# Two attention layers and two feed-forward layers on one core: halved expert copies, moved sums and normalisations, a reordered attention start

## The diff under test

Six things change. The transposed adjacency and the adjacency are summed by TensorE in its accumulator, with the identity as one operand, and VectorE's two sums go away. For the first three batches GpSimd normalises instead of VectorE. The copies of the down weights are made in halves, the first once the first half of the gate product is done (not in the last slot), and the group read in place is multiplied last. Sixteen products of the identity are put on TensorE after the fifth scatter has landed. In attention's first steps the probabilities come before the experts' sums, two normalisations come one step later, and the third batch's transposition moves from step 1 to step 8. The loads of the last layer's weights wait for all eight gathers rather than four.

```diff
-        TOKENS_AT = {0: 1, 1: 2, 9: 3}
+        TOKENS_AT = {0: 1, 8: 2, 9: 3}
...
-            sp.wait_ge(S["yg_in3"], 16)
+            sp.wait_ge(S["yg_in7"], 16)
...
-                inv_std(2 * b, 2).then_inc(S["rstd_ok"], 1)
+                ins = inv_std(2 * b, 2)
+                if b == B - 1:
+                    ins.then_inc(S["rstd_ok"], 1)
+                else:
+                    link(pool, "pool_step", n, ins)
+                    for t in (2 * b, 2 * b + 1):
+                        pool.tensor_scalar(ln_sb[:, t, :], x_sb[:, t, :], mv[:, t, 0:1], rstd[:, t:t + 1],
+                                           ALU.subtract, ALU.mult).then_inc(S["ln_ok"], 1)
...
-                                        in_=ln_sb[:, t, :], in_offset=None).then_inc(S["scat_out"], 16)
+                                        in_=ln_sb[:, t, :], in_offset=None).then_inc(S["scat_mid" if t == T - 4 else "scat_out"], 16)
...
+            def stage_halves(buffer, s, w):                       # ScalarE
+                weights = w[:, bass.ds(fourth[s], 1)].rearrange("p a c i -> p (a c i)")
+                act.wait_ge(S["gate_half"], s + 2)
+                act.copy(wst[buffer][2][0][:, 0:512], weights[:, 0:512])
+                act.wait_ge(S["gate_ps"], s + 2)
+                act.copy(wst[buffer][2][0][:, 512:1024], weights[:, 512:1024]).then_inc(S["wst3_ok"], 1)
...
-                    if b and r == 8:
-                        normalize(b - 1)
...
-                    link(dve, "dve_step", n, dve.tensor_tensor(asum[:, i, :], ps[adjT_bank(b)][:, i * N:(i + 1) * N], adj[:, t, :], ALU.add))
-                for i in range(2):
-                    t = 2 * b + i
-                    dve.scalar_tensor_tensor(out=x_sb[:, t, :], in0=asum[:, i, :], scalar=gam[:, 3:4],
+                    dve.scalar_tensor_tensor(out=x_sb[:, t, :], in0=ps[adjT_bank(b)][:, i * N:(i + 1) * N], scalar=gam[:, 3:4],
                                              in1=x_sb[:, t, :], op0=ALU.mult, op1=ALU.add).then_inc(S["x1_ok"], 1)
...
+            def stage_halves(buffer, s, w):                       # VectorE
+                for h, done in enumerate(("gate_half", "gate_ps")):
+                    dve.wait_ge(S[done], s + 2)
+                    at = slice(512 * h, 512 * h + 512)
+                    for k in (1, 2):
+                        weights = w[:, bass.ds(expert[s, k], 1)].rearrange("p a c i -> p (a c i)")
+                        parts = wst[buffer][k - 1]
+                        ins = dve.tensor_copy(parts[h] if len(parts) == 2 else parts[0][:, at], weights[:, at])
+                ins.then_inc(S["wst_ok"], 1)
...
                 if s == SLOTS - 1:
                     dve.wait_ge(S["up_ps"], SLOTS)
+                    stage(s % 2, s, down_sb)
                 else:
-                    dve.wait_ge(S["gate_ps"], s + 2)
-                stage(s % 2, s, down_sb)
+                    stage_halves(s % 2, s, down_sb)
...
+                    if b == 0:
+                        dve.wait_ge(S["x2_ok"], t + 1)
+                        ins = dve.bn_stats(stats[:, t, :], x_sb[:, t, :])
...
                     maxima(s)
+                if s >= 1:
+                    probabilities(s - 1)
                 if s < 2:
                     add_experts(s + 2)
-                if s >= 1:
-                    probabilities(s - 1)
-                if s in (1, 2):
-                    normalize_batch(s + 1)
+                if s in (2, 3):
+                    normalize_batch(s)
...
                 for i in range(2):
+                    pe.matmul(ps[adjT_bank(b)][:, i * N:(i + 1) * N], ident[:, :], adj[:, 2 * b + i, :], start=True, stop=False,
+                              skip_group_check=True)
                     for j in range(2):
-                        mm = pe.transpose(ps[adjT_bank(b)][:, i * N + j * P:i * N + (j + 1) * P],
-                                          adj[:, 2 * b + j, i * P:(i + 1) * P], ident[:, :])
-                mm.then_inc(S["adjT_ps"], 1)
+                        mm = pe.matmul(ps[adjT_bank(b)][:, i * N + j * P:i * N + (j + 1) * P],
+                                       adj[:, 2 * b + j, i * P:(i + 1) * P], ident[:, :], start=False, stop=(j == 1),
+                                       skip_group_check=True)
+                mm.then_inc(S["asum_ps"], 1)
...
-                    pe.matmul(out[0:BR], tokens[:, c * P:c * P + BR], w[:, bass.ds(e, 1), c, :].rearrange("p a i -> p (a i)"),
-                              start=first, stop=last)
                     for k in range(1, PER):
                         rows = slice(k * BR, (k + 1) * BR)
-                        mm = pe.matmul(out[rows], tokens[:, c * P + k * BR:c * P + (k + 1) * BR], staged(k, c, chunks),
-                                       start=first, stop=last)
+                        pe.matmul(out[rows], tokens[:, c * P + k * BR:c * P + (k + 1) * BR], staged(k, c, chunks),
+                                  start=first, stop=last)
+                    mm = pe.matmul(out[0:BR], tokens[:, c * P:c * P + BR], w[:, bass.ds(e, 1), c, :].rearrange("p a i -> p (a i)"),
+                                   start=first, stop=last)
+                    if done == "gate_ps" and first:
+                        mm.then_inc(S["gate_half"], 1)
...
+            pe.wait_ge(S["scat_mid"], 16)
+            for _ in range(16):
+                pe.matmul(ps[0][:, 0:P], ident[:, :], ident[:, :], start=True, stop=True)
             before = None
             tokens_in(0)
```

More of the change, by code:

```diff
@@ L74, in program @@
         left = big[:, 22528:23040].rearrange("p (b m) -> p b m", b=2)
-        asum = big[:, 23040:23552].rearrange("p (b m) -> p b m", b=2)
         ctx_sb = big[:, 23552:24064].rearrange("p (t d) -> p t d", t=T)
@@ L196, in program @@
             sim_ps sim_ok sig_ok kvrT_ps kvrT_ok a_ps a_ok wkr_zero wrT_ps wrT_ok fold_ps fold_ok woT_ps woT_ok m_ps m_ok
-            gam_ok adj_ok adjT_ps stat_ok base_ok x1_ok stat1_ok rstd_ok ln_ok
-            lnT_ps lnT_ok logit_ps route_ok onehot_ok rank_ps pos_ok slot_ok scat_out
-            xs_in0 xs_in1 xs_in2 xsT_ps xsT_ok gate_ps up_ps silu_ok hid_ok hidT_ps hidT_ok y_ps ys_ok wst_ok wst3_ok counts_ok ys_out0 ys_out1
+            gam_ok adj_ok asum_ps stat_ok base_ok x1_ok stat1_ok rstd_ok ln_ok
+            lnT_ps lnT_ok logit_ps route_ok onehot_ok rank_ps pos_ok slot_ok scat_out scat_mid
+            xs_in0 xs_in1 xs_in2 xsT_ps xsT_ok gate_half gate_ps up_ps silu_ok hid_ok hidT_ps hidT_ok y_ps ys_ok wst_ok wst3_ok counts_ok ys_out0 ys_out1
             yg_in0 yg_in1 yg_in2 yg_in3 yg_in4 yg_in5 yg_in6 yg_in7 rope_q_in stat2_ok rstd2_ok ln2_ok ln2T_ps ln2T_ok
@@ L294, in _ @@
                 sp.dma_start(rope_sb[row:row + count, :, chunk, :], rope_v[at:at + count, :, j, :]).then_inc(S["rope_q_in"], 16)
-            sp.wait_ge(S["scat_out"], 16 * T)
+            sp.wait_ge(S["scat_mid"], 16)
+            sp.wait_ge(S["scat_out"], 16 * (T - 1))
             def slot_in(j, s):
@@ L557, in stage_down @@
                     act.wait_ge(S["up_ps"], SLOTS)
+                    stage(s % 2, s, down_sb)
                 else:
-                    act.wait_ge(S["gate_ps"], s + 2)
-                stage(s % 2, s, down_sb)
+                    stage_halves(s % 2, s, down_sb)
             act.wait_ge(S["slot_ok"], 1)
@@ L567, in _ @@
             stage_up(0)
-            act.wait_ge(S["scat_out"], 16 * T)
+            act.wait_ge(S["scat_mid"], 16)
+            act.wait_ge(S["scat_out"], 16 * (T - 1))
             tokens_T(0)
@@ L750, in new_x @@
             def new_x(b):
-                dve.wait_ge(S["adjT_ps"], b + 1)
+                dve.wait_ge(S["asum_ps"], b + 1)
                 dve.wait_ge(S["base_ok"], 2 * b + 2)
                 dve.wait_ge(S["gam_ok"], 2)
-                dve.wait_ge(S["adj_ok"], 2 * b + 2)
                 for i in range(2):
                     t = 2 * b + i
-                    link(dve, "dve_step", n, dve.tensor_tensor(asum[:, i, :], ps[adjT_bank(b)][:, i * N:(i + 1) * N], adj[:, t, :], ALU.add))
-                for i in range(2):
-                    t = 2 * b + i
-                    dve.scalar_tensor_tensor(out=x_sb[:, t, :], in0=asum[:, i, :], scalar=gam[:, 3:4],
+                    dve.scalar_tensor_tensor(out=x_sb[:, t, :], in0=ps[adjT_bank(b)][:, i * N:(i + 1) * N], scalar=gam[:, 3:4],
                                              in1=x_sb[:, t, :], op0=ALU.mult, op1=ALU.add).then_inc(S["x1_ok"], 1)
@@ L768, in normalize @@
             def normalize(b):
-                dve.wait_ge(S["rstd_ok"], b + 1)
+                dve.wait_ge(S["rstd_ok"], 1)
                 for t in (2 * b, 2 * b + 1):
@@ L816, in _ @@
             dve.tensor_scalar(slot_e[:, :], slot_f[:, :], float(E - 1), None, ALU.min).then_inc(S["slot_ok"], 1)
-            dve.wait_ge(S["scat_out"], 16 * T)
+            dve.wait_ge(S["scat_mid"], 16)
+            dve.wait_ge(S["scat_out"], 16 * (T - 1))
             expert = {}
@@ L884, in add_experts @@
```

(10 more changed lines are left out.)

## The computation

```python
# x: (4, 256, 256), ctx: (4, 256, 64)
# 1. a graph attention: similarity, the 76 largest of each row kept, symmetrised
sim = einsum('bhnd,bhmd->bnm', Q, K) / (sqrt(d) * H)
threshold = top_k(sim, 76)[0][:, :, -1:]
A = sigmoid(sim) * (sim >= threshold)
A = (A + swapaxes(A, -1, -2)) * 0.5
x = x + (1 - g) * layernorm(x) + g * A            # g = sigmoid(gamma_raw)
# 2. a mixture of 8 experts, one expert for each token
h = layernorm(x); route = sigmoid(h @ router_w); e = argmax(route)
x = x + max(route) * ((silu(h @ gate_w[e]) * (h @ up_w[e])) @ down_w[e])
# 3. latent cross attention: 16 heads, rotary embedding, softmax over 256 keys
x = x + attention(layernorm(x), ctx)
# 4. a feed-forward layer with weights rounded to -1, 0, 1 and quantised rows
x = x + qlinear(silu(qlinear(layernorm(x), w_gate)) * qlinear(layernorm(x), w_up), w_down)
```

## Baseline

| | before |
|---|---|
| median of three runs | 490.05 us |
| profiled execution, its span | 488.47 us, 486.6 us |
| mean granted TensorE clock | 0.943 |
| busy: TensorE, VectorE, ScalarE, GpSimd | 85%, 73%, 56%, 31% |
| chain that ended last: TensorE, VectorE | 65%, 22% |

### Its profile

The page is one execution under the profiler, slowest core; times in us unless marked ns, Lnnn a source line. Parts: engine busy times, 40 slices in busy tenths (PEclk is TensorE's granted clock), DMA queues, the critical chain, the costliest instruction groups (busy, mean ns, idle before and its releaser), DMA issues.

```text
span 486.6 us, 8452 instructions
## 1 busy us (share of the span) xinstructions
PE 412.3 (85%) x2828; PEld 274.9 (56%) x2832; DVE 355.3 (73%) x857; ACT 273.6 (56%) x675; POOL 150.7 (31%) x276
## 2 busy tenths in 40 slices
PE   5878952307999988879999999999999999889984
PEld 2466632202443334667777777777777767667742
DVE  3999998404777743797888788888888884658775
ACT  4466720213777751146866666766666765558874
POOL 4977340160000006543443234443334440101100
PEclk9999975556999999999999999999999999999989
DMA  7983549861111103700000000000000000000001
GB/s 205 326 221 106 205 156 374 267 188 42 31 37 45 34 24 110 247 0 2 1 1 1 2 0 1 1 2 1 1 0 2 1 0 3 1 0 1 22 23 44
DMA packets 32649, 33.21 MB, mean 68 GB/s; under 512 B 10592, under 2 KB 27488, under 8 KB 32352
## 3 DMA queue, kind: packets, MB, share of 16 engines
q1 hardware_dynamic: 31840, 30.59, 19.9%
q0 software_dynamic: 768, 2.10, 1.3%
HBM read 27.96 MB, written 4.72 MB: 67 GB/s over the span
## 4 chain that ended last, share of the span: by engine, by line
PE 65%; DVE 22%; issue 4%; ACT 3%; DMA 3%; POOL 2%; SPq 0%; DVEq 0%; ACTq 0%; POOLq 0%
PE psum L1263 17%; PE psum L1198 11%; PE psum L1286 6%; PE psum L1275 6%; DVE big L733 6%; PE psum L1308 6%; PE psum L1332 6%; PE psum L1296 5%; DVE m L726 5%; PE psum L1402 2%; POOL moe_in L391 1%; DVE big L907 1%; PE psum L1223 1%; ACT big L670 1%; DVE stats L707 1%
## 5 line engine op out<-in xcount | busy, mean ns | idle before, releaser
L1263 PE MATMUL psum<-lnT,a_all 128*128 128x256 f32 x384 | 91.2, 387 | 0.7 <-ACT lnT L591 0.7
L907 DVE TENSOR_TENSOR big<-psum,rope_sb 128x768 f32<-128x768 f32 x64 | 58.3, 953 | 36.4 <-PE psum L1263 36.4
L1263 PEld LDWEIGHTS psum<-lnT,a_all 128*128 128x128 f32 x384 | 70.4, 190 | 20.8 <-issue 11.5
L408 POOL TENSOR_TENSOR big<-big 64x512 f32<-64x512 f32 x31 | 39.3, 1266 | 118.2 <-DVE big L907 112.8
L608 ACT ACTIVATE ln_sb<-psum,nmax 128x256 f32<-128x256 f32 x128 | 60.2, 481 | 17.2 <-DVE nmax L915 17.2
L924 DVE TENSOR_SCALAR ln_sb<-ln_sb,rsum 128x256 f32<-128x256 f32 x128 | 61.3, 538 | 1.1
L620 ACT COPY big<-psum 128x512 f32<-128x512 f32 x64 | 34.4, 589 | 48.3 <-PE psum L1296 48.3
L832 DVE COPY wst<-big 128x1024 f32 x45 | 30.1, 692 | 29.8 <-PE psum L1202 16.6
L915 DVE TENSOR_REDUCE nmax<-psum 128x2 f32<-128x512 f32 x64 | 41.2, 686 | 8.3 <-PE psum L1286 8.0
L538 ACT COPY ln<-big 128x1024 f32 x30 | 31.3, 1048 | 24.5 <-PE psum L1202 16.7
L409 POOL TENSOR_TENSOR big<-big 64x512 f32<-64x512 f32 x31 | 39.5, 1274 | 1.8
(11 more groups left out here) (200 smaller groups left out, 872.2 us busy)
## 6 DMA issues: line engine op xcount, KB each, us to landing
big<-in_L_ffn_gate_w_dram SPq DMA_DIRECT2D x1, 4096.0 KB, 15.7
big<-in_L_ffn_up_w_dram SPq DMA_DIRECT2D x1, 4096.0 KB, 14.5
big<-in_L_ffn_down_w_dram SPq DMA_DIRECT2D x2, 2048.0 KB, 9.0
big<-in_L_xattn_Wq_dram SPq DMA_DIRECT2D x1, 2048.0 KB, 11.7
big<-in_L_xattn_Wo_dram SPq DMA_DIRECT2D x1, 2048.0 KB, 10.4
big<-in_L_xattn_w_kc_q_dram SPq DMA_DIRECT2D x1, 1536.0 KB, 16.7
moe_in<-zero SPq DMA_DIRECT2D x1, 1280.0 KB, 6.0
ln_sb<-moe_in SPq DMA_DIRECT2D x10, 128.0 KB, 2.2
```

Source lines behind the costliest of these rows:

```text
L907: ins = dve.tensor_tensor(prod[:, s % 2, at, :], q, rope_sb[:, k], ALU.mult)
L1263: mm = pe.matmul(ps[bank + j // 2][:, (j % 2) * N:(j % 2 + 1) * N], a_all[:, p, c, at:at + P], lnT[:, c, b * N:(b + 1) * N], start=(c == 0 ...
```

## Timing with the edit

New time over old: 0.985, so faster.

The changed kernel takes 482.96 us (median of four runs, 482.81 to 483.39), beside 490.37 us of the kernel before on the same chip: a ratio of 0.985, with a 95% interval of 0.9824 to 0.9877. In a second measurement it took 482.92 us (six runs, 481.46 to 484.31) beside 488.51 us, 0.9885 (0.9851 to 0.9918). So the gain is 5.6 to 7.4 us, and the forecast of 481.6 us missed by 1.3 us. The two profiled executions have spans of 486.6 us and 480.9 us, 5.7 us apart.

What follows compares the result with a forecast made beforehand. VectorE's selections were taken to bound the kernel until about 83 us, with TensorE gapless from attention's start. Layer 1 3.7, fillers 1.4, copies 0.3 and attention 3.0 sum to 8.4 us, giving 481.6 us, range 477.5 to 486.5.

Steps and rivals of the forecast that it cites:

- the earlier statistics: Start of attention: computing the statistics earlier was to gain 0.2 us, beside about 2.8 us from putting the probabilities first.
- off the path: Start of attention: the later loads and the shifted third batch were said not to affect the time; no gain was counted.
- GpSimd and TensorE have room for it: Layer 1, first three batches: both engines can take VectorE's sums and normalisations, saving 5.8 us, called 5.3 for overlap.
- the last batch's: End of layer 1: the last batch's sum on TensorE takes 3.6 us instead of 2.0, giving back 1.6 us.
- the term: Expert loop: halved copies gain little, 0.3 us, because TensorE was busy 44.9 of 46.0 us.
- The strongest way to a slower kernel: Expert loop: half-copies' fixed costs make TensorE wait 1 us in each of ten slots; about 496 us; slower: chance 0.04.
- The other half of that story: Layer 1, same slower case: GpSimd's normalisation slows VectorE's selections by as much as it relieves VectorE.

## Afterwards

### Why the prediction was right in its total and wrong in its parts

The forecast was 8.4 us, to 481.6 us; measured are 5.6 and 7.4 us in two measurements. The main cause of the gain is the start of attention, where the probabilities now come ahead of the experts' sums and the third batch's normalisation and transposition no longer stand in TensorE's way: putting all of that back, with the statistics and the later loads of weights, costs 3.7 us (486.65 against 482.9 us; 2.8 us by the ratios). The halved copies come next, 1.9 us by the ratios of two kernels measured side by side. Layer 1 (VectorE's sums and normalisations given to TensorE and GpSimd) and the fillers (sixteen products of the identity, meant to raise TensorE's clock before the experts), forecast at 5.1 us, together gave 1.8 us at the second slot, the second block of 128 tokens.

That the total came out near is in part luck: 3.3 us too much were put down for layer 1 and the fillers, 0.8 us or more too little for the copies, and at the start of attention two omissions cancelled.

**Attention: right in size, but not in all of its mechanism.** The first probabilities were said to stand behind about 3 us of sums and statistics, and the lead to last because TensorE runs without gaps afterwards: 2.8 us, and 0.2 for the earlier statistics. The lead grew by 0.19 us between the first sum and the normalisation (2.89 to 3.08) and by 3.0 us up to the transposition of the first probabilities (6.07), and 5.7 us were left at the end. VectorE's sums and statistics did hold the probabilities for 2.9 us. But the probabilities with their reciprocals took 2.4 us in the new place and 1.3 us in the old, which costs 1.0 us. **The step that failed here was to call the shifted third batch "off the path"**: in the kernel before, its normalisation and transposition stood for 1.2 us between the finished probabilities (216.23 us) and their transposition (217.42 us), and TensorE's wait of 2.54 us ended with that normalisation. Now the probabilities are transposed 0.06 us after they are done. The two omissions, 1.0 us lost and 1.1 us won, cancel. Put back alone, the start of attention cost 3.7 us, more than forecast; in the traced execution about 1.4 us went to a clock that was at 0.50 from 215 to 217 us, after TensorE had been idle for 2.82 us and had then only made transposes for about 1.6 us.

**Layer 1: the step that failed was "GpSimd and TensorE have room for it".** VectorE was to save 5.3 us, and it did lose its six sums and six normalisations (2.5 and 3.0 us busy in the kernel before), but it then waited 5.3 us for TensorE's sums instead of 1.2 us for its transposes. Of that, 3.9 us are the last batch's, whose cost was forecast well (3.6 us); the other 1.4 us were not forecast. In those batches the sums stand in TensorE's queue behind its folding of weights and the products of the batch before, and the engine is busy for 10.56 of the 12 us from 58 us on; the chain of waits now runs through it. VectorE's selections end 3.6 us sooner rather than 5.3, and the scatter of the tokens starts 1.88 us sooner rather than 3.7.

**The fillers: the steps that failed were their sizes and adding their gain to layer 1's.** They were said to delay the transposes of the tokens by 2 us and to save 3.4 us. With layer 1 changed they delayed them by about 2.5 us and saved 2.2 us, and without them the kernel took 483.0 us, no different. Nor do the two parts add: without fillers the second slot starts 2.5 us sooner than in the kernel before, with layer 1 as before and the fillers in 2.2 us, and with both 1.8 us (1.7 to 2.5 us over five traces). The fillers start when the fifth scatter has landed, and that is fixed not by layer 1 but by the loads beside it: they start at 104.74 us with layer 1 changed and at 104.89 us with layer 1 as before, although the first scatter is issued at 94.84 and 97.02 us. The transfers were busy the whole time from 80 to 104 us, and the median scatter took 4.7 us to land instead of 2.6. So the fifth scatter was issued earlier and landed at the same time, the fillers ended at about 111.2 us, and in one of the changed kernel's two traces tokens that were there at about 108.7 us waited for them; in the other the tokens came late themselves (loads issued at 108.43 us). With the rotary tables' 0.75 MB moved out of the scatter's way the median scatter landed in 2.9 us and the kernel took 480.93 us.

The Trainium skill, "DMA: Bandwidth & Descriptors", section "Issuing engines are not separate DMA queues", says that transfers started by different engines run on the same 16 transfer engines and interleave there. The trace agrees: GpSimd's scatters and SyncE's table loads slowed each other; a scatter took 4.7 us beside the tables and 2.9 us once they were moved, a table load of 128 KB 6.4 us and then 2.7 us.

**Halved copies: the term was too small, since its reading could not show the wait.** TensorE's 44.9 busy us of 46.0 were taken to mean that it hardly waits for a copy, so 0.3 us were put down. In fact the kernel before waited 0.36 us for the last copy in the slot shown and 2.7 us over nine slots; part of that was given back within the slots, and the halves gained 1.1 us between the traces and 1.4 us when undone alone. Busy time could not show it: products come every 0.43 us and each is recorded with 0.59 to 0.63 us, so a gap of 0.2 us is covered wholly and a longer one in part.

The Trainium skill, "Perfetto Trace Analysis", section "Tensor Engine Instruction (MATMUL, LD_WEIGHTS)", says that the end of a TensorE instruction is estimated from its size, and not observed. The trace agrees: only the starts, 0.78 us apart with whole copies and 0.43 with halves, told the two apart.

The strongest way to a slower kernel, that half-copies would make TensorE wait 1 us in each slot, did not come: a half takes 0.43 us on VectorE against 0.69 for a whole copy, and its first half is moved into time in which VectorE was waiting for the gate product. The other half of that story, slower selections beside GpSimd's normalisation, did not come either: a search for maxima took 412 ns before and after. (Its price, from the prediction's own terms, adds up to about 495 us and not 496.)

Open: the order of the probabilities, the third batch's transposition and the later loads of the last layer's weights were undone only together. The traces give the first two 2.9 and 1.1 us of waiting; what the loads are worth is not known.

### What to carry to other kernels

Two gains on the way to the same event do not add where a third thing fixes the event: ask which wait ends last once both are in, and what filler work is tied to. Where an engine's records are longer than their pitch, read its waits from start to start at the seam between two stages, not from its busy share. Work moved to an engine that is idle on average must also fit where it is queued, behind what that engine does at that moment. Before a step is called off the path, look at which operation ends the wait there: at the start of attention it was this step, and not the one the wait was put down to.

### What the runs showed of the hardware that was not expected

VectorE's four products of the probabilities, from 209.13 us on, took 2.16 us when GpSimd was adding rotary products beside them for most of the time (GpSimd busy from 207.97 to 210.6 us) and 1.14 us in the kernel before, where GpSimd was on two small operations from 215.15 to 216.3 us. With the start of attention put back they took 1.14 us again. That GpSimd's work is what slows them fits these traces, but no run changes it alone.

TensorE's clock after the fillers was fragile: with the fillers' end 1.07 us ahead of the tokens, and only the tokens' short transposes in the 2.5 us before the first products, it was back at 0.50 from 111 to 114 us, though it had been at 1.00 from 108 to 110.
